# First layer's h products of two blocks taken from SBUF in the head of a graph kernel, with an earlier load of the first weights and another form of warm product

## The edit

- The h products with `w_1` of output blocks 0 and 1 (`DIRECT = 2`) are no longer done at chunks 4 and 9 from `h_old`; the new `head_times_wa(b)` does them from `h_head`, behind the turns of head blocks 1 and 2. They begin the accumulation in `main`, so the first chunk of these blocks no longer does.
- Blocks 0 and 1 of h are neither stored to `h_mem` nor loaded from it; counts of semaphores follow.
- The second halves of the first two blocks' turns go to `main[:, 1]`, and every product with `w_b` goes to `made`; it waits for the splitting of the one before.
- The first two weight loads are issued on SyncE's queue, `w_b` ahead of x of the second block and `w_1` behind it (before: on ScalarE's and GpSimd's queues), and `w_1` is split before the loop over the blocks.
- The warm work is 16 products of 512 columns of zeros in the type of `lo`, in place of 28 transposes of the identity.

```diff
@@ -50,7 +50,9 @@
 HEAD_RING = 4
 HEAD_CHUNKS = NC // NB
 
-WARM = 28
+WARM = 16
+
+DIRECT = 2
 
 HALVED = 2
 
@@ -172,7 +174,6 @@
         main = ctx.enter_context(nc.psum_tensor("main", [P, 2, K, BW], f32))
         turned = ctx.enter_context(nc.psum_tensor("turned", [P, K, BW], f32))
         made = ctx.enter_context(nc.psum_tensor("made", [P, IT, D], f32))
-        made_of = [made[:, :, :], main[:, 1, :, :].rearrange("p k (t d) -> p (k t) d", d=D)]
 
         raw_full = [sem(f"raw_full{r}") for r in range(RING)]
         pair_full = [sem(f"pair_full{r}") for r in range(PAIR_RING)]
@@ -239,6 +240,7 @@
         product = sem("product")
         const_step = sem("const_step")
         ones_ready = sem("ones_ready")
+        nothing_ready = sem("nothing_ready")
 
         block = ctx.enter_context(nc.Block())
 
@@ -256,6 +258,14 @@
         def head_chunks(b):
             return range(b * HEAD_CHUNKS, (b + 1) * HEAD_CHUNKS) if b >= 0 else range(0)
 
+        def h_piece(q, k):
+
+            return (q - DIRECT) * K + k
+
+        def head_stores(s):
+
+            return 2 * sum(b >= DIRECT and b % HEAD_RING == s for b in range(NB))
+
         def head_part(part, b):
             return h_head[:, part, b % HEAD_RING, :]
 
@@ -268,7 +278,7 @@
 
         def half_turned(half):
 
-            return half_of(main[:, 0, :, :] if half else turned[:, :, :], half)
+            return half_of(main[:, 1, :, :] if half else turned[:, :, :], half)
 
         def tiles(b):
             return slice(b * IT, (b + 1) * IT)
@@ -356,7 +366,9 @@
         def _(sp):
             for t in range(0, IT, 2):
                 sp.dma_start(x_all[:, 0, t, :], x_rows[0, :, t, :]).then_inc(x_first[t], 16)
+            sp.dma_start(w_raw[0], w[W_ORDER[0][0], :, :, :]).then_inc(w_loaded[0], 16)
             sp.dma_start(x_all[:, 1, :, :], x_rows[1, :, :, :]).then_inc(x_loaded[0], 16)
+            sp.dma_start(w_raw[1], w[W_ORDER[1][0], :, :, :]).then_inc(w_loaded[1], 16)
 
             def load_chunk(n):
                 sp.dma_start(raw_at(n), adj_t[n // NC % NB, n % NC, :, :]).then_inc(raw_full[raw_slot(n)], 16)
@@ -384,7 +396,7 @@
 
             def load_pair(i):
                 if i == 0:
-                    sp.wait_ge(h_used, 2 * NB * K)
+                    sp.wait_ge(h_used, h_piece(2 * NB, 0))
                 elif i == 1:
                     for place in (1, 2):
                         sp.wait_ge(made_stored[place], 16 * place_uses(place))
@@ -435,7 +447,8 @@
                                  ).then_inc(head_stored[b % HEAD_RING], 16)
 
             for b in range(NB):
-                store_head(b)
+                if b >= DIRECT:
+                    store_head(b)
                 for c in head_chunks(b - 1):
                     if c + RING < NC:
                         load(c + RING)
@@ -472,12 +485,12 @@
                                     base=0, pattern=[[-1, P]], channel_multiplier=1).then_inc(const_step, 1)
             nc.gpsimd.memset(rn[:, :], 0.0).then_inc(const_step, 1)
             pool.wait_ge(x_loaded[0], 16)
-            for n in range(1, 4):
+            for n in range(2, 4):
                 pool.dma_start(w_raw[n], w[W_ORDER[n][0], :, :, :]).then_inc(w_loaded[n], 16)
 
             def load_h(q, k):
-                if q or k:
-                    pool.wait_ge(h_used, q * K + k)
+                if h_piece(q, k):
+                    pool.wait_ge(h_used, h_piece(q, k))
                 if q >= NB:
                     pool.wait_ge(h_stored, 16 * (q - NB + 1))
                 pool.dma_start(h_old[:, :, :].bitcast(f32), h_mem[layer_of(q), q % NB, k, :, :, :]
@@ -525,16 +538,14 @@
                 pool.dma_start(rn_row[:, b % 2, :], rn_mem[b:b + 1, :].partition_broadcast(P)
                                ).then_inc(rn_loaded[b % 2], 16)
 
-            pool.wait_ge(head_stored[0], 32)
-            load_h(0, 0)
-            load_h(0, 1)
-            for ring in head_stored:
-                pool.wait_ge(ring, 32 * NB // HEAD_RING)
-            load_h(1, 0)
+            for s in range(HEAD_RING):
+                pool.wait_ge(head_stored[s], 16 * head_stores(s))
+            load_h(DIRECT, 0)
             for q in range(1, NB):
                 store_h(q)
-                load_h(q, 1)
-                load_h(q + 1, 0)
+                if q >= DIRECT:
+                    load_h(q, 1)
+                    load_h(q + 1, 0)
                 if q == 5:
                     store_row(1, row_early, rn_mem, NORM_GROUPS[0])
             pool.wait_ge(rows_used, PIECES)
@@ -629,14 +640,15 @@
                     return
                 act.wait_ge(turned_done, b + 1)
                 if b >= HEAD_RING:
-                    act.wait_ge(head_stored[b % HEAD_RING], 32 * (b // HEAD_RING))
-                    act.wait_ge(made_done, b - HEAD_RING + 1)
+                    act.wait_ge(made_done, b - HEAD_RING + 2)
+                    if b - HEAD_RING >= DIRECT:
+                        act.wait_ge(head_stored[b % HEAD_RING], 32)
                 nc.scalar.activation(head_part(HI, b).rearrange("p (k n) -> p k n", k=K), turned[:, :, :],
                                      ACT.Copy).then_inc(h_hi_ready, 1)
 
             def head_g(b):
                 act.wait_ge(made_done, b + 1)
-                g_hi_from(made_of[b % 2], g_hi[0], b)
+                g_hi_from(made[:, :, :], g_hi[0], b)
 
             def after_graph_1(c, q):
                 b, half = q - 1, (q - 1) % 2
@@ -748,7 +760,6 @@
 
             for t in range(1, IT, 2):
                 act.dma_start(x_all[:, 0, t, :], x_rows[0, :, t, :]).then_inc(x_first[t], 16)
-            act.dma_start(w_raw[0], w[W_ORDER[0][0], :, :, :]).then_inc(w_loaded[0], 16)
             act.wait_ge(const_step, 2)
             nc.scalar.activation(col_b[:, 0:2], ones[:, :], ACT.Sqrt)
             nc.scalar.activation(ones_r[:, :], ones[:, :], ACT.Copy).then_inc(ones_ready, 1)
@@ -758,6 +769,7 @@
             half_h(0, 0)
             ln_root(2, OTHER)
             half_h(0, 1)
+            split_w(1)
             for b in range(NB):
                 head_h(b)
                 if b + 1 < NB:
@@ -766,8 +778,8 @@
                     split_chunk(c)
                 if b % 2 == 0 and b + 2 < NB:
                     ln_root(b // 2 + 3, TWO)
-                if b < 2:
-                    split_w(b + 1)
+                if b == 1:
+                    split_w(2)
                 head_g(b)
             split_w(3)
             for c in head_chunks(NB - 1):
@@ -883,7 +895,7 @@
 
             def head_g(b):
                 dve.wait_ge(g_hi_ready, b + 1)
-                lo_of(g_lo[0][:, tiles(b), :], made_of[b % 2], g_hi[0][:, tiles(b), :]).then_inc(g_lo_ready, 1)
+                lo_of(g_lo[0][:, tiles(b), :], made[:, :, :], g_hi[0][:, tiles(b), :]).then_inc(g_lo_ready, 1)
 
             def split_chunk(n):
                 if n >= LO_RING:
@@ -934,7 +946,7 @@
                 elif place == 0:
                     dve.wait_ge(fold_ready, NB)
                 elif place == 1:
-                    dve.wait_ge(h_used, NB * K)
+                    dve.wait_ge(h_used, h_piece(NB, 0))
                 elif place == 2:
                     dve.wait_ge(made_done, 2 * NB)
                 else:
@@ -1006,8 +1018,8 @@
                           relu=True).then_inc(h_lo_ready, 1)
                 if c == SPLIT_MADE:
                     if q == 1:
-                        for ring in head_stored:
-                            dve.wait_ge(ring, 32 * NB // HEAD_RING)
+                        for s in range(HEAD_RING):
+                            dve.wait_ge(head_stored[s], 16 * head_stores(s))
                     dve.wait_ge(g_hi_ready, q + NB)
                     lo_of(g_lo[1][:, tiles(b), :], made[:, :, :], g_hi[1][:, tiles(b), :]).then_inc(g_lo_ready, 1)
 
@@ -1103,6 +1115,7 @@
                 count_chunk(c)
                 split_chunk(c)
 
+            nc.vector.memset(lo[:, 0, 0:BW].bitcast(f32), 0.0).then_inc(nothing_ready, 1)
             for t in range(IT):
                 dve.wait_ge(x_first[t], 16)
                 last = ln_sums([x_all[:, 0, t, :]], t)
@@ -1246,7 +1260,7 @@
                 for t in range(IT):
                     pe.wait_ge(normed, IT * b + t + 1)
                     for k in range(K):
-                        place = main[:, 0, :, :] if b < HALVED and t >= IT // 2 else turned
+                        place = main[:, 1, :, :] if b < HALVED and t >= IT // 2 else turned
                         ins = nc.tensor.transpose(place[:, k, t * P:(t + 1) * P],
                                                   x_all[:, b, t, k * P:(k + 1) * P], ident[:, :])
                     if b < HALVED and t == IT // 2 - 1:
@@ -1256,12 +1270,20 @@
             def head_times(b):
                 if b >= HALVED:
                     pe.wait_ge(h_lo_ready, b + 1)
-                if b >= 2:
-                    pe.wait_ge(g_lo_ready, b - 1)
```

(25 more changed lines are left out.)

## The computation

```python
h = maximum(_layernorm(x), 0)                       # x [4096, 256]
# two layers, W1 and W2 are [512, 256]:
h = relu(concatenate([h, adj @ h], axis=1) @ W1)    # adj [4096, 4096]
h = relu(concatenate([h, adj @ h], axis=1) @ W2)
x = x + h
h = maximum(_layernorm(x), 0)
inc = adj + (adj > 0) / norm_of_row(adj > 0)
x = x + (inc @ h) / sum_of_row(inc)
```

## Baseline

| | |
|---|---|
| median of 3 runs | 1177.19 us (1176.72 to 1177.31) |
| the profiled execution | 1176.86 us, its span 1175.1 us |
| PE busy | 1164.9 us (99%) |
| DVE busy | 991.3 us (84%) |
| ACT busy | 629.5 us (54%) |
| DMA | 363.84 MB, mean 310 GB/s |
| all waits of PE | 2.2 (main <- DVE h_head), 1.6 (made <- POOL rn), 1.2 (turned <- ACT x_all), 1.0 (made <- DVE h_head) us |

### Profiler output for the unedited kernel

The page is one execution under the profiler, slowest core; times in us unless marked ns, Lnnn a source line. Parts: engine busy times, 40 slices in busy tenths (PEclk is TensorE's granted clock), DMA queues, the critical chain, the costliest instruction groups (busy, mean ns, idle before and its releaser), DMA issues.

```text
span 1175.1 us, 14963 instructions
## 1 busy us (share of the span) xinstructions
PE 1164.9 (99%) x5377; PEld 973.0 (83%) x5377; DVE 991.3 (84%) x923; ACT 629.5 (54%) x847; POOL 59.0 (5%) x111
## 2 busy tenths in 40 slices
PE   7999999999999999999999999999999999999998
PEld 7888888888888888888888888888888888888886
DVE  7977878778887877878888889788998989989986
ACT  6555656555655643354544544545676666666331
POOL 1000000000000000000000000000000000000000
PEclk8999999999999999999999999999999999999999
DMA  9778888888888877898899999999999999998550
GB/s 367 255 242 314 309 315 304 322 316 304 303 319 311 315 259 282 295 320 312 313 337 308 319 311 312 328 311 358 391 379 365 373 376 348 370 384 307 217 178 36
DMA packets 102617, 363.84 MB, mean 310 GB/s; under 512 B 11280, under 2 KB 11856, under 8 KB 102544
## 3 DMA queue, kind: packets, MB, share of 16 engines
q1 hardware_dynamic: 88544, 313.82, 74.3%
q0 software_dynamic: 13568, 48.54, 11.6%
q10 hardware_dynamic: 432, 0.52, 0.1%
HBM read 305.14 MB, written 57.70 MB: 309 GB/s over the span
## 4 chain that ended last, share of the span: by engine, by line
PE 98%; DVE 1%; DMA 1%; ACTq 0%; ACT 0%; issue 0%; DVEq 0%
PE main L1227 31%; PE main L1229 31%; PE main L1228 31%; PE made L1229 1%; PE made L1227 1%; PE made L1228 1%; PE made L1305 1%; DMA xblk<-w 1%; PE turned L1250 0%; DVE stats L834 0%; PE turned L1282 0%; DVE h_head L826 0%; DVE made L1222 0%; DVE nat L1220 0%; DVE g_lo L826 0%; DVE mv L842 0%
## 5 line engine op out<-in xcount | busy, mean ns | idle before, releaser
L1229 PE MATMUL main<-lo,g_hi 128*128 128x512 f32 x1280 | 498.3, 389 | 0.0
L1227 PE MATMUL main<-hi,g_hi 128*128 128x512 f32 x1200 | 469.7, 391 | 0.0
L1228 PE MATMUL main<-hi,g_lo 128*128 128x512 f32 x1200 | 467.0, 389 | 0.0
L727 ACT ACTIVATE hi<-raw 128x1024 fp32r<-128x1024 f32 x256 | 270.3, 1060 | 278.9 <-PE main L1229 210.8
L826 DVE TENSOR_TENSOR lo<-raw,hi 128x1024 fp32r<-128x1024 f32 x256 | 313.1, 1223 | 125.5 <-PE main L1229 121.2
L1229 PEld LDWEIGHTS main<-lo,g_hi 128*128 128x128 f32 x1280 | 240.2, 188 | 50.5
L1227 PEld LDWEIGHTS main<-hi,g_hi 128*128 128x128 f32 x1200 | 225.3, 188 | 47.5 <-issue 0.6
L1228 PEld LDWEIGHTS main<-hi,g_lo 128*128 128x128 f32 x1200 | 225.4, 188 | 45.2
L904 DVE SCALAR_TENSOR_TENSOR acc<-raw,acc 128x1024 f32<-128x1024 f32 x120 | 146.2, 1218 | 0.7
L1227 PE MATMUL main<-hi_last,g_hi 128*128 128x512 f32 x336 | 130.9, 390 | 0.0
L1228 PE MATMUL main<-hi_last,g_lo 128*128 128x512 f32 x336 | 130.7, 389 | 0.0
(11 more groups left out here) (160 smaller groups left out, 1130.5 us busy)
## 6 DMA issues: line engine op xcount, KB each, us to landing
raw<-adj_t SPq DMA_DIRECT2D x280, 512.0 KB, 5.9
rows_late<-adj_rows SPq DMA_DIRECT2D x64, 512.0 KB, 8.0
inc_mem<-made SPq DMA_DIRECT2D x46, 512.0 KB, 6.7
h_old<-h_mem POOLq DMA_DIRECT2D x32, 512.0 KB, 6.8
nat<-adj_rows SPq DMA_DIRECT2D x32, 512.0 KB, 5.7
xblk<-adj_rows SPq DMA_DIRECT2D x32, 512.0 KB, 5.9
raw_first<-inc_mem SPq DMA_DIRECT2D x22, 512.0 KB, 6.4
raw_first<-adj_t SPq DMA_DIRECT2D x22, 512.0 KB, 5.5
```

Source lines behind the costliest of these rows:

```text
L727: nc.scalar.activation(hi_at(n), raw_at(n), ACT.Copy).then_inc(hi_ready, 1)
L1227: nc.tensor.matmul(dest, stationary[HI], moving[HI], start=start, stop=False)
L1228: nc.tensor.matmul(dest, stationary[LO], moving[HI], start=False, stop=False)
L1229: return nc.tensor.matmul(dest, stationary[HI], moving[LO], start=False, stop=stop)
```

## On the chip

Run time stayed within half a per cent, down by 0.36%.

The changed kernel takes 1173.73 us (median of 9 runs, 1173.00 to 1174.43) against 1177.31 us before (9 runs, 1176.72 to 1178.59): ratio 0.9964, 95% interval 0.9955 to 0.9973, so 3.6 us faster. The profiled execution took 1173.12 us, its span 1171.3 us.

What follows compares the result with a forecast made beforehand. TensorE is held first by its inputs and clock, then its own work. 5.4 us leave the later stream, the first chunk starts 0.4 later: 5.0 us saved, likeliest 1172.2 us, range 1170.2 to 1174.4.

Steps and rivals of the forecast that it cites:

- the moved work: Four calls of h's products, 24 of 512 columns at 0.226 us each, 5.4 us, moved from the later stream ahead of the first chunk.
- The terms in the head: Ahead of the first chunk: wait filled 2.21 us, clock drop gone 1.6, VectorE's chain earlier 1.2; together 5.0 against 5.4 moved in.
- Starting VectorE's chain earlier: Second block: first weights land sooner, so VectorE need not come to its sums only at 8.90; chain starts 1.2 us earlier.
- The clock's fall at that product: Behind the 2.21 us wait the clock dropped to 0.50 at 22 us; expected away if products fill the wait, 1.6 us.
- The first chunk was put 0.4 us later: End of the head: 5.0 us saved against 5.4 moved in, so the first chunk starts 0.4 us later than before.
- VectorE kept up: Chunk 3: low part began at 35.97, TensorE took it at 37.83; with the chain 1.2 us earlier that slack stays.
- The picture of the wait: TensorE's 2.21 us wait ending at 20.50, ahead of the second block's product with w_b, is filled by moved products.
- the form of the warm products: First block: warm products of another form change only whether the clock holds there; VectorE's chain would hide that gain.
- whatever the first 26 us save, the end should keep: Behind the 2.21 us wait ending at 20.50 no later TensorE wait shows, so the head's saving should reach the end.

## Looking back

### Why the prediction was right, and what it left out

The forecast was faster, 1172.2 us (5.0 us less), range 1170.2 to 1174.4. Measured: 1173.73 us, 3.6 us less.

**The main cause of the gain.** The h products of blocks 0 and 1 (5.4 us of TensorE's time) were taken from a stream in which TensorE never waits and put into one in which it waits for VectorE. With everything changed the first half of them ran from 13.99 to 17.0 us, between the second block's turns and the 19.05 us at which VectorE's low part of h came, and cost nothing; the second half, 2.8 us behind the third block's turns, was paid for by the second block's product with w_b in front, which came 1.45 us earlier and was 1.5 us shorter. The first chunk started at 25.62 us instead of 25.76. Behind it TensorE's lead grew by 5.6 us, the moved work (5.4 by the forecast), and its last product started at 1165.42 us instead of 1170.68: 5.3 us. With the early weights and the other warm products alone, nothing moved, that product came only 0.3 us earlier in the trace, and the median was 1.2 us lower.

**The terms in the head held, one of them partly by luck.** Starting VectorE's chain earlier by splitting the first weights sooner was put at 1.2 us; the second block's product with w_b started 1.45 us earlier. This term moves with the landing of those weights: their split began at 7.63 us before, and at 5.64, 6.18 and 7.06 us in three executions with the early load. The clock's fall at that product was expected gone, 1.6 us, because the moved products would fill the wait in front: from its start to the next turns it took 2.95 us (19.05 to 22.00) instead of 4.5 (20.50 to 24.97), 1.5 us. But the wait was not filled, and with it the clock held in three traces and fell in a fourth, so this gain was not certain. The first chunk was put 0.4 us later and came 0.14 us earlier. VectorE kept up: the low part of chunk 3 began at 34.39 us and TensorE took it at 37.57.

**The picture of the wait was only half right.** The prediction let the moved products fill the wait of 2.21 us ahead of the second block's product with w_b. They did not: TensorE still waits 2.05 us at that place. The first block's product with w_b ran at the full clock and ended 3.8 us earlier (13.20 us instead of 16.99), so there was room for both. The prediction had written that gain off as hidden behind VectorE's chain, and had put it down to the form of the warm products; in the traces it goes with the earlier weights instead (see Clock, below). With the weights and the warm products changed and nothing moved, the gain was hidden: the wait grew to 4.74 us, the clock fell in it to 0.50, and the last product came 0.3 us earlier. With the move alone it came 2.7 us earlier, with both 5.3. In the traces the moved products turned the room into work. The medians are less sharp (1.2, 1.5 and 3.6 us, of which the end took some 1.5 from each of the last two, as told next), and their spread does not let one say that either part needs the other.

**The step that failed: "whatever the first 26 us save, the end should keep".** TensorE shows no later wait that mattered, but the end of the program waited for another engine: of 5.3 us at the last product 3.6 reached the median, 3.8 the profiled span. The program ends when every engine has arrived. Before, the last was SyncE, with the last store landed (1174.9 us); GpSimd's closing drain, 6.1 us long, was over at 1174.4. After, SyncE was through at 1169.6 us, but GpSimd's drain took 7.9 us and ended at 1171.1. From the last product to the end it was 5.9 us instead of 4.4. With GpSimd's last store issued by SyncE in both kernels, so that the drain ends over 40 us before the program does, both took 4.4 us, and the medians were 1177.43 and 1172.16 us, 5.3 apart (10 and 4 runs; all four lie below the fastest of the nine of the changed kernel). So the drain took back about 1.5 us. That the changed kernel's time still lay inside the range owes something to luck: the head gave 0.5 us more than forecast, by another route, and the end took 1.5 us.

The Trainium skill, DMA: Bandwidth & Descriptors, section SWDGE vs HWDGE vs iDMA, has plain transfers go to SP or ACT, and only accumulating, casting or irregular ones to GpSimd. The pair of runs agrees for this place: a plain 512 KB store moved from GpSimd to SyncE cost the kernel before nothing (ratio 1.0002, 0.9992 to 1.0011), and in the changed kernel the 1.5 us at the end were gone from the trace.

A smaller loss lies where the third product begins: in the profiled execution TensorE's lead over before fell from 5.7 to 5.27 us at about 820 us, around a wait of 0.19 us for ScalarE's high part of a pair that came late from memory. With the move alone 0.3 us were lost near the same place; with GpSimd's last store moved the lead stayed at 5.6 us, and with the 28 transposes as warm products it stayed at 5.2 us, so it comes and goes between executions.

**Clock.** It differs between executions of the same head, and with it the time. At the first block's product it goes with the early load of the weights: it was 0.50 in the three traces without it, behind a wait of 1.16 to 2.18 us ahead of the first turns, and 1.00 in the five with it, behind a wait of 0 to 0.90 us. The form of the warm products did not matter: with 28 transposes in place of the 16 products of zeros the changed kernel took 1173.87 us, and its clock never fell in the head either. At the second block's product it is less sure. In an execution with four spare loads added behind the head, the changed kernel's clock did fall to 0.50 at 20 us, at the end of the wait of 2.07 us. That cost 1.5 us, and the first weights, landing later, another 1.0; TensorE's lead behind the head was 3.3 us instead of 5.7. The Trainium skill, TensorE: Matmul & The Clock Gate, Part 1: The HAM clock gate, says that the gate looks at the engine in a free-running rhythm, so that the same kernel meets it at another phase from run to run. The traces agree as far as durations go: the same 16 warm products took 6.55 us in one execution and 6.10 in the other, single ones between 0.79 and 0.39 us, though the granted clock reads 1.00 throughout both. The runs of the changed kernel, 1173.0 to 1174.4 us, spread about as far as such a fall costs (1.5 us at the second block's product), or as the landing of the weights moves the head, but which of them had either no trace shows.

**Left open.** Why the drain takes 7909 ns in all four profiled kernels with the moved products whose last transfer is GpSimd's, and 6112 ns in the two without them. It isn't the number of GpSimd's transfers: with four loads put back, 102 in all, it was 7909 ns, and with 102 in the kernel that moved nothing, 6112 ns. Whether the moved products and the early weights need each other, or simply add, is open too.

### What to carry to other kernels

When TensorE is the bound but stands idle in the head, move products into the idle time whose inputs are on chip there; a gain that a chain on another engine would hide can become real with such work to fill it, so look at the two parts together (at the last product 0.3 and 2.7 us apart and 5.3 together in the traces here; by the medians, once the 1.5 us at the end are added back, the difference is within the spread). And once work leaves the main stream, look at what else the end waits for: compare, on each engine's queue, when its closing drain ends, and keep GpSimd's last transfer well ahead of the last store.

### What the runs showed of the hardware that was not expected

- GpSimd's closing drain lasts microseconds behind its last transfer: 6.1 us or 7.9 us in six traces where its last store had landed, to the nanosecond the same within each group. It starts behind the program's own wait for that store to land (issue at 1160.11 us, drain at 1163.2 us), so it was over only 9.1 us (kernel before) and 11.0 us (changed kernel) behind the issue of GpSimd's last store. In the two kernels with that store moved, where GpSimd's queue ends with loads that it does not wait for, the drain took 9.4 and 12.2 us.
- It is on no chain and in no group of busy instructions, as its queue is not counted: only the rows of the closing line show it.
- The clock held through waits of 2.05 to 2.08 us in three executions and fell at the end of one of 2.07 us in a fourth, at the same place of the same head; in a wait of 4.74 us it fell.
